# Scanning twelve instead of eight of 16 pairs of tiles in one run, with their old states added by TensorE

## Chip, cores and metric

One Trainium2 chip, one of its cores. The metric is the device time of one execution in microseconds; before the change it is 2045.2 us, the median of 3 runs (2042.56 to 2046.23).

## What is computed

The reference is one block of a network on an input of 2 batches, 1024 positions and 128 channels: a layer norm with scale and shift from a conditioning vector, a state-space layer whose output feeds back into its own inputs, a gated residual, and then a mixture of 12 experts with its own residual. The time goes into the state-space layer. It iterates a fixed point eight times and evaluates it once more, each time with a recurrence over all positions:

```
def step(h, inp):
    dt_t, u_t, b_t, c_t = inp
    h = jnp.exp(dt_t[:, :, None] * A) * h + (dt_t * u_t)[:, :, None] * b_t[:, None, :]
    y = jnp.einsum('bdn,bn->bd', h, c_t) + D * u_t
    return (h, y)
...
def fp_step(y_prev):
    x_tilde = (x - y_prev) @ W_mix.T + y_prev
    bc = _shift1(y_prev) @ W_bc.T
    Bt = bc_normalize(B0 + bc[..., :D_STATE])
    Ct = bc_normalize(C0 + bc[..., D_STATE:])
    y = _selective_scan(x_tilde, delta, A, Bt, Ct, D)
    return layer_norm(y)
y0 = jnp.zeros_like(x)
y_star = jax.lax.fori_loop(0, FP_ITERS, lambda i, y: y + STEP * (fp_step(y) - y), y0)
y = fp_step(y_star)
```

There are 256 inner channels and 16 states per channel, so 4096 independent recurrences for each batch and each of the nine evaluations.

## The kernel before, in words

The 1024 positions are cut into four chunks of 256 (c = 0 to 3). In a chunk the nine evaluations run in turn for both batches: 18 units u, of which even ones are batch 0 and odd ones batch 1. A unit's 4096 recurrences are 32 tiles of 128 rows and 256 positions. Two neighbouring tiles make a pair (0 to 15), four tiles a group g (0 to 7). Each engine has its own instruction stream, written out by hand; semaphores order the engines against each other. Units 1 to 16 of a chunk are a loop on every engine (eight rounds of two units).

For each group of a unit: ScalarE forms the products U = v * B (`v_times_b`, line 480). TensorE transposes them into a bank of PSUM, `ups`, four transposes a pair (`inputs`, line 1376); the four banks are a ring, so a pair's transposes wait for the scan four pairs earlier. VectorE scans (`scans`): h = decay * h + ups along the 256 positions, into `hring`. GpSimd (POOL) multiplies the group by the C tile (`multiply`, line 393) and copies the last column of each tile into `hcar` (line 396), the state with which the next chunk begins. TensorE sums over the states (`reduce`, line 1353), and the result goes through the chain of the layer norm: ScalarE copies it (line 556), TensorE turns it back (`back_y`, line 1394), VectorE takes statistics and a reciprocal (lines 861 to 871), ScalarE normalises (line 544), TensorE turns it (`forth_n`, line 1403), VectorE updates y (line 878). From the new y TensorE mixes the inputs of the batch's next unit (`mix_x`, `mix_bc`, `mix_y`, lines 1301, 1308, 1316), and VectorE takes them up (`bc_copy` at 820, sum at 827, reciprocal at 838, `v_mixed` at 843, `xd_in` at 847). While one batch is scanned, the other's chain runs between the scans.

The places of these steps are set by tables of numbers (`D_STATS` and so on for VectorE: after which tile a step stands; `P_BACK` and so on for TensorE: after which group and where in it). VectorE's steps stand after tiles 7, 8, 9, 13, 16, 18, 20, 20 and 23. Where two tiles are scanned in one run, a step that belongs after either of them stands after the run.

A pair can be scanned in one instruction of 512 positions (line 912) instead of two of 256 (line 922) if the second tile's first decay is zero, so that nothing of the first tile flows into it. In chunk 0 old states are zero, and 15 of 16 pairs go so (`PAIRS_0`). In later chunks the second tile's old state, times its first decay, must then come in through `ups`: VectorE forms these products once a chunk (`first_states`, line 1027, into `hca`) before it zeroes the decays (`restart`, line 1035); TensorE transposes them (`states_T`, line 1484), ScalarE copies them to `hcaT` (line 652), and in each unit from the chunk's second on TensorE adds, behind the third transpose of such a pair, one column (line 1382):

```
if state:
    pair = PAIRS.index(2 * g + k)
    r = pair % 4 * EV * NB + row
    one = ident[0:4 * EV * NB, r:r + 1] if isinstance(r, int) else ident[0:4 * EV * NB, bass.ds(r, 1)]
    last = MM(ups[:, bank, at:at + 1], hcaT[:, pair // 4, :], one, start=False, stop=True,
              skip_group_check=True)
```

In chunks 1 to 3 this is done for eight pairs, 0 to 3 and 12 to 15 (`PAIRS`). A chunk's first unit scans single tiles.

Of the kernel before, what the change touches and what calls it, by code (L numbers as in the profile page):

```python
# [19 lines left out]
ACT = mybir.ActivationFunctionType  # L20
AX = mybir.AxisListType

NB, L, DM = 2, 1024, 128
# [5 lines left out]
EV = 9  # L29
# [21 lines left out]
D_STATS, D_AGGR, D_NORM, D_UPDATE, D_COPY, D_SUM, D_INVERSE, D_INPUTS, D_DX = \  # L51
    (7, 8, 9, 13, 16, 18, 20, 20, 23)
PAIRS_0 = tuple(m for m in range(16) if m != 4)
PAIRS = (0, 1, 2, 3, 12, 13, 14, 15)


A_C, A_END, A_COPY, A_ROOT, A_NORM = (2, 4, 4, 5, 6)
# [11 lines left out]
def adaln_block_kernel(nc, hidden, WinT, WxT, Wdt9, AlogS, WbcT, WzyT, WmixT, chanT, WoutT,  # L69
                       Ws1, bs1T, Ws2, bs2, We1, be1T, We2, be2, Wr, br, cT, wmod, consts, out):  # L70
    ctx = ExitStack()
    with ctx:
        def sb(name, shape, dt=F32):
            return ctx.enter_context(nc.sbuf_tensor(name, shape, dt))
# [41 lines left out]
        decay = sb("decay", [128, NTILE // 2, NB, 2, T])  # L116
        yT = sb("yT", [128, NB, 2, T + 1])
        ylast = sb("ylast", [128, EV + 1, NB, 2])
        hcar = sb("hcar", [128, EV, NB, NTILE])
        hca = sb("hca", [128, 2, 4, EV, NB])  # L120
        hcaT = sb("hcaT", [4 * EV * NB, 2, 128])

        v = sb("v", [128, NB, NT, DI])
        xD = sb("xD", [128, NB, NT, DI])
# [25 lines left out]
        mm = ps("mm", [128, 2, 512])  # L150
# [42 lines left out]

        def states_before(c):

            return 2 * c + 4 * max(c - 1, 0)

        def alone(eng):

# [265 lines left out]
        def _(act):  # L465
            A = nc.scalar.activation
# [171 lines left out]
            def chunk(c, more):  # L638
                for n in range(8, 16):
                    decays(c, n)  # L640

                act.wait_ge(v_ok, c * UC + 1)
                act.wait_ge(bn_ok, c * UC + 1)
                for n in range(4):
                    for tt in range(NT):
                        last = A(U[:, 3, tt, :, 32 * n:32 * n + 32], v[:, 0, tt, :].rearrange("p (k d) -> p k d", k=8),
                                 ACT.Copy, scale=Bn[:, 0, tt, 12 + n:13 + n])
                last.then_inc(quarter, 4)

                def carry_out():  # L650
                    act.wait_ge(hca_T, c)
                    A(hcaT[:, :, :].rearrange("p k m -> p (k m)"), mm[0:4 * EV * NB, 1, 64:320], ACT.Copy).then_inc(hca_ok, 1)

                form(c * UC + 1, 1, carry_out if c else None)
                with act.Fori(0, EV - 1) as i:
                    u = c * UC + i * 2
                    n = c * (UC - 2) + i * 2 + 1
                    slot(u + 1, 1, i, n)
                    slot(u + 2, 0, i, n + 1)
                w = c * UC + UC - 2  # L660
                if more:
                    norm_in(c + 1)

                def ahead():

                    act.wait_ge(u_ok, (w + 1) * 16 + 8)
                    delta_in(c + 1)
                slot(w + 1, 1, EV - 1, last=True, nxt=False, ahead=ahead if more else None)
                head(1, EV - 1)
                for blk in range(2):  # L670
                    act.wait_ge(summed, (w + 1) * 8 + 7 + blk)
                    A(yTs[:, blk, :], yps[:, blk, 0:T], ACT.Copy).then_inc(y_ev, 1)
                if more:
                    xm_out(c + 1)
                root(w + 1)
                normalise(w + 1)
                y_final(w + 1, 1)
                if more:
                    c_tiles((c + 1) * UC, 0)
                for m in range(2):  # L680
                    act.wait_ge(z_mm, c * 2 + m + 1)
                    A(sT[:, m, :], yps[:, m, :], ACT.Silu).then_inc(z_silu, 1)
                if not more:
                    act.wait_ge(row_mm, 1)
                    A(rows[:, 0:2, :, :].rearrange("p k b d -> p (k b d)"), mm[:, 1, :], ACT.Copy).then_inc(row_sb, 1)
                    A(rows[:, 2, :, :].rearrange("p b d -> p (b d)"), mm[:, 0, 0:NB * DM], ACT.Copy).then_inc(row_sb, 1)
                if more:
                    c_out((c + 1) * UC, 0)
                    decay_start(c + 1)
# [91 lines left out]
            for c in range(NC):  # L781
                act.wait_ge(y_in[c], 32)
                for k in range(NTT):
                    x = c * NTT + k
# [5 lines left out]
        def _(dve):  # L790
            V = nc.vector
# [230 lines left out]
            def first_states(c):  # L1022

                dve.wait_ge(carried, c * UC * 8)
                for b in range(NB):
                    for x, m0 in enumerate((0, 12)):
                        V.tensor_tensor(
                            hca[:, x, :, 1 - b:EV, b],
                            hcar[:, 1 - b:EV, b, 2 * m0:2 * m0 + 8].rearrange("p i (m k) -> p m i k", k=2)[:, :, :, 1],
                            decay[:, m0:m0 + 4, b, 1, 0:1].to_broadcast([128, 4, EV - 1 + b]), ALU.mult).then_inc(hca_in, 1)  # L1030

            def restart(b, c):

                every = decay[:, :, b, 1, 0:1] if c == 0 else                     decay[:, :, b, 1, 0:1].rearrange("p (x m) o -> p x (m o)", x=4)[:, 0:4:3, :]
                V.memset(every, 0.0).then_inc(hca_in, 1)

            def chunk(c, more):
                pairs = PAIRS if c else PAIRS_0

                def states():  # L1040
                    dve.wait_ge(decay_ok, c * 16 + 16)
                    if c:
                        first_states(c)
                        dve.wait_ge(hca_in, states_before(c) + 4)
                    restart(1, c)
                scans(c * UC, 0, 0, True, first=c * 16,
                      after=mixed(c * UC + 1, 1, c * (UC - 1) + 1) + [(18, states)])
                dve.wait_ge(scanned, c * UC * 16 + 16)
                restart(0, c)
                dve.wait_ge(hca_in, states_before(c + 1))  # L1050
                with dve.Fori(0, EV - 1) as i:
                    u = c * UC + i * 2
                    m = c * (UC - 1) + i * 2 + 1

                    scans(u + 1, 1, i, False, after=chain(u, 0) + mixed(u + 2, 0, m + 1), pairs=pairs)
                    scans(u + 2, 0, i + 1, False, after=chain(u + 1, 1) + mixed(u + 3, 1, m + 2), pairs=pairs)
                w = c * UC + UC - 2
                if more:
                    ln1_stats(c + 1, True)
                after = chain(w, 0, last=True)  # L1060
                if more:
                    after = [(1, lambda: ln1_norm(c + 1, True)), (5, lambda: ln1_mod(c + 1))] + after
                scans(w + 1, 1, EV - 1, True, after=after, pairs=pairs)
                if more:
                    softplus(c + 1, 0, S_STATS)
                stats(w + 1)
                aggregate(w + 1)
                if more:
                    softplus(c + 1, S_STATS, S_NORM)
                normalise(w + 1)  # L1070
                if not more:
                    for k in range(NC - 1):
                        f_stats(k)
                if more:
                    norms_0(c + 1)
                    softplus(c + 1, S_NORM, S_UPDATE)
                    inverse((c + 1) * UC)
                if more:
                    softplus(c + 1, S_UPDATE, S_SILU)
                if more:  # L1080
                    first_drep(c + 1)

                dve.wait_ge(z_silu, c * 2 + 2)
                V.tensor_tensor(sT[:, :, :].rearrange("p k (b t) -> p k b t", b=NB),
                                sT[:, :, :].rearrange("p k (b t) -> p k b t", b=NB),
                                yT[:, :, :, 1:T + 1].rearrange("p b k t -> p k b t"), ALU.mult).then_inc(s_ok, 1)
                if more:
                    keep_h(c + 1)
                    first_inputs(c + 1)
                if not more:  # L1090
                    f_norm(0)
                dve.wait_ge(o_mm, c + 1)
                for b in range(NB):
                    V.tensor_scalar(gated[:, b * T:(b + 1) * T], yps[:, 0, b * T:(b + 1) * T], modT[:, 2, b:b + 1],
                                    None, ALU.mult).then_inc(o_sc, 1)
                residual(c, True)
# [117 lines left out]
            for q in range(4):  # L1214
                m = slice(8 * q, 8 * q + 8)
# [72 lines left out]
        def _(pe):  # L1288
# [179 lines left out]
            def chunk(c, more):  # L1468
# [9 lines left out]
                    pe.wait_ge(setup_dve, 4)  # L1478
                    mix(c * UC + 1, 1)
                def states_T():  # L1480
                    pe.wait_ge(hca_in, states_before(c) + 4)
                    pe.wait_ge(m_step, c * UC + 2)
                    for x in range(2):
                        last = TR(mm[0:4 * EV * NB, 1, 64 + 128 * x:192 + 128 * x],
                                  hca[:, x, :, :, :].rearrange("p m i b -> p (m i b)"), ident[:, :])
                    last.then_inc(hca_T, 1)
# [300 lines left out]
```

## Time and profile before

| what | before |
|---|---|
| runs | 2046.23, 2045.2, 2042.56 us |
| profiled execution | 2047.11 us, span 2045.3 us |
| mean granted TensorE clock | 0.968 |
| VectorE (DVE) busy | 1863.7 us, 91%, 3058 instructions |
| TensorE (PE) busy | 1716.6 us, 84%, 14448 matmuls |
| GpSimd (POOL) busy | 1587.5 us, 78% |
| ScalarE (ACT) busy | 1581.8 us, 77% |

The span runs from the first to the last instruction; the execution's own time is 1.8 us longer. Busy shares are means over the whole span, in which the four chunks take up the time to about 1843 us and the experts the rest. The matmuls overlap one another, so TensorE's busy time is not a measure of how near it is to its limit; waits and starts in the timeline tell that better.

### The profile page before, as it was taken

How to read it: one execution, taken by the hardware profiler on the slowest of the kernel's cores; microseconds unless marked ns; L12 is line 12 of the kernel's file. 1: busy time of each engine (PE TensorE's matmuls, PEld its weight loads, DVE VectorE, ACT ScalarE, POOL GpSimd, SP SyncE). 2: the span in 40 equal slices, each digit the busy share in tenths (PEclk: the TensorE clock that was granted, in tenths of full speed). 3: DMA queues.
4: the chain of work that ended last, by engine and by line, in shares of the span. 5: the costliest groups of instructions: out<-in, count | busy, mean ns of one | idle time of the engine just before them, and what ended most of it. 6: DMA issues, size and time to landing. Idle time of an engine off the chain costs nothing.

```text
span 2045.3 us, 46943 instructions
## 1 busy us (share of the span) xinstructions
PE 1716.6 (84%) x14448; PEld 1257.8 (61%) x14448; DVE 1863.7 (91%) x3058; ACT 1581.8 (77%) x4193; POOL 1587.5 (78%) x1294
## 2 busy tenths in 40 slices
PE   3788888887899889987898899887888998877984
PEld 2565665654666666655666666655666666655884
DVE  3899999998999999998999999987999999986565
ACT  2888888876888888867888888867888888862453
POOL 0799899884888888875788888874888888862674
PEclk7999999999999999989999999988999999997998
DMA  5000000000000000000000000000000000022113
GB/s 53 1 1 0 0 0 0 0 0 1 2 0 0 0 0 0 0 1 1 2 0 0 0 0 0 0 1 1 2 0 0 0 0 0 0 96 84 28 51 93
DMA packets 58450, 21.25 MB, mean 10 GB/s; under 512 B 38934, under 2 KB 54956, under 8 KB 58380
## 3 DMA queue, kind: packets, MB, share of 16 engines
q1 hardware_dynamic: 55628, 14.74, 3.3%
q0 software_dynamic: 2752, 5.64, 1.1%
q8 instruction: 36, 0.59, 0.1%
q14 instruction: 34, 0.28, 0.0%
HBM read 15.46 MB, written 4.92 MB: 10 GB/s over the span
## 4 chain that ended last, share of the span: by engine, by line
PE 29%; DVE 16%; POOL 12%; issue 9%; ACT 9%; DMA 1%; DVEq 1%; POOLq 0%; SPq 0%; ACTq 0%
PE ups L1376 11%; POOL gring L393 9%; DVE hring L912 7%; PE yps L1353 5%; PE mm L1316 4%; ACT U L480 4%; ACT nrm L544 2%; PE mm L1308 2%; DVE hring L922 2%; DVE U L973 1%; POOL y_rows L441 1%; PE ups L1382 1%; DVE xD L847 1%; POOL U L434 1%; ACT nmr L541 1%
## 5 line engine op out<-in xcount | busy, mean ns | idle before, releaser
L393 POOL TENSOR_TENSOR gring<-hring,crep 128x1024 f32<-128x1024 f32 x576 | 1364.4, 2369 | 236.4 <-DVE hring L922 148.1
L480 ACT ACTIVATE U<-v,Bn 128x256 f32<-128x256 f32 x2176 | 896.2, 498 | 0.0
L912 DVE TENSOR_TENSOR_SCAN hring<-decay,hcar,ups 128x512 f32<-128x512 f32 x663 | 793.6, 1259 | 15.6 <-PE ups L1376 13.6
L1376 PE MATMUL ups<-ident,U 128*128 128x128 f32 x4608 | 726.3, 283 | 14.0 <-ACT U L480 5.2
L1376 PEld LDWEIGHTS ups<-ident,U 128*128 128x128 f32 x4608 | 549.7, 149 | 221.2 <-issue 151.9
L922 DVE TENSOR_TENSOR_SCAN hring<-decay,hcar,ups 128x256 f32<-128x256 f32 x978 | 662.2, 728 | 11.9 <-ACT decay L526 10.0
L1353 PE MATMUL yps<-gring,sel 128*32 128x256 f32 x4608 | 373.0, 394 | 127.8 <-POOL gring L393 125.1
L1353 PEld LDWEIGHTS yps<-gring,sel 128*32 128x32 f32 x4608 | 91.9, 108 | 233.0 <-POOL gring L393 189.1
L1316 PE MATMUL mm<-imix,yT 128*128 128x256 f32 x544 | 129.0, 380 | 0.0
L204 POOL TENSOR_TENSOR U<-v,Bn 128x1024 f32<-128x1024 f32 x16 | 39.4, 2489 | 114.1 <-DVE v L843 114.1
L1382 PEld LDWEIGHTS ups<-ident,hcaT 72*128 72x128 f32 x816 | 124.6, 193 | 0.0
L1382 PE MATMUL ups<-ident,hcaT 72*128 (+1 forms) x816 | 115.3, 211 | 0.0
L396 POOL COPY hcar<-hring 128x4 f32 (+1 forms) x576 | 111.4, 193 | 0.0
L1316 PEld LDWEIGHTS mm<-imix,yT 128*128 128x128 f32 x544 | 98.1, 190 | 10.5
L1333 PE MATMUL mm<-ident,cexp 128*128 128x128 f32 x576 | 75.8, 275 | 27.6 <-ACT cexp L501 26.1
L556 ACT ACTIVATE yTs<-yps 128x256 f32<-128x256 f32 x136 | 51.0, 375 | 61.1 <-PE yps L1353 59.9
L501 ACT ACTIVATE cexp<-bcs,rn 128x512 f32<-128x512 f32 x144 | 94.9, 706 | 0.0
L498 ACT ACTIVATE Bn<-bcs,rn 128x16 f32<-128x16 f32 x144 | 36.5, 300 | 66.8 <-DVE rn L838 66.8
L1333 PEld LDWEIGHTS mm<-ident,cexp 128*128 128x128 f32 x576 | 65.5, 142 | 30.1 <-issue 20.3
L1394 PE MATMUL mm<-ident,yTs 128*128 128x128 f32 x288 | 48.4, 292 | 37.0 <-ACT yTs L556 34.7
L507 ACT ACTIVATE crep<-mm 128x512 f32<-128x512 f32 x144 | 76.1, 577 | 2.1 <-PE mm L1333 2.1
L1394 PEld LDWEIGHTS mm<-ident,yTs 128*128 128x128 f32 x288 | 31.1, 144 | 72.8 <-ACT yTs L556 63.0
(244 smaller groups left out, 2127.4 us busy)
## 6 DMA issues: line engine op xcount, KB each, us to landing
decay<-in_We SPq DMA_DIRECT2D x12, 384.0 KB, 7.3
decay<-in_We SPq DMA_DIRECT2D x12, 192.0 KB, 7.1
gring<-y_rows SPq DMA_DIRECT2D x8, 256.0 KB, 4.9
xmid<-in_hidden SPq DMA_DIRECT2D x8, 128.0 KB, 3.0
h_rows<-U SPq DMA_DIRECT2D x4, 256.0 KB, 2.3
out<-xmid SPq DMA_DIRECT2D x8, 128.0 KB, 1.9
U<-h_rows,nx POOLq DMA_INDIRECT x43, 2.8
y_rows<-U,nx POOLq DMA_INDIRECT x43, 2.3
```

Source lines behind the costliest of these rows:

```text
L393: nc.gpsimd.tensor_tensor(gring[:, g % 4, :, :], hring[:, g % 4, :, :], crep[:, b, q:q + 1, :].to_broadcast([128, 4, T]), ALU.mult).then_i ...
L396: nc.gpsimd.tensor_copy(car, hring[:, g % 4, :, T - 1]).then_inc(carried, 1)
L480: last = A(U[:, q, tt, :, 32 * n:32 * n + 32], v[:, b, tt, :].rearrange("p (k d) -> p k d", k=8), ACT.Copy, scale=Bn[:, b, tt, 4 * q + n:4 ...
L501: A(cexp[:, tt, :, :], bcs[:, tt, 1, :].rearrange("p (n o) -> p n o", o=1).to_broadcast([128, NS, 32]), ACT.Copy, scale=rn[:, tt, 1:2]).th ...
L912: V.tensor_tensor_scan(hring[:, g % 4, 2 * k:2 * k + 2, :].rearrange("p j t -> p (j t)"), decay[:, tile // 2, b, :, :].rearrange("p j t -> ...
L922: last = V.tensor_tensor_scan(hring[:, g % 4, j, :], decay[:, tile // 2, b, j % 2, :], ups[:, (2 * g + k) % 4, (j % 2) * T:(j % 2 + 1) * T ...
L1316: last = MM(mm[:, 0, tt * DI:(tt + 1) * DI], yT[:, b, k, 1 + 128 * tt:129 + 128 * tt], imix[:, k, :], start=False, stop=(k == 1), skip_gro ...
L1333: last = TR(mm[:, q // 2, (q % 2) * T + 128 * tt:(q % 2) * T + 128 * tt + 128], cexp[:, tt, 4 * q:4 * q + 4, :].rearrange("p n d -> p (n d ...
L1353: last = MM(yps[32 * j:32 * j + 32, g % 2, 0:T], sel[:, :], gring[:, g % 4, j, :], start=False, stop=(g // 2 == 3), skip_group_check=True)
L1376: last = MM(ups[:, bank, at:at + 128], U[:, q, tt, 4 * blk + j, :], ident[:, :], start=True, stop=not state, is_transpose=True, skip_group ...
L1382: last = MM(ups[:, bank, at:at + 1], hcaT[:, pair // 4, :], one, start=False, stop=True, skip_group_check=True)
L1394: last = TR(mm[:, 0, tt * DI + 128 * blk:tt * DI + 128 * blk + 128], yTs[:, blk, 128 * tt:128 * tt + 128], ident[:, :])
```

## The change

`PAIRS` becomes the three blocks of four pairs that begin at 0, 8 and 12, so pairs 8 to 11 (tiles 16 to 23, groups 4 and 5) are scanned in one run too in chunks 1 to 3. `hca`, `hcaT`, the products, the transposes and the copy grow from two blocks to three, the counts of the semaphore `hca_in` with them, and `restart` writes its zeros in two memsets, since the pairs no longer lie at one regular distance.

```diff
-PAIRS = (0, 1, 2, 3, 12, 13, 14, 15)
+BLOCKS = (0, 8, 12)
+PAIRS = tuple(m + k for m in BLOCKS for k in range(4))
...
-        hca = sb("hca", [128, 2, 4, EV, NB])
-        hcaT = sb("hcaT", [4 * EV * NB, 2, 128])
+        hca = sb("hca", [128, len(BLOCKS), 4, EV, NB])
+        hcaT = sb("hcaT", [4 * EV * NB, len(BLOCKS), 128])
...
         def states_before(c):
-            return 2 * c + 4 * max(c - 1, 0)
+            return 2 * min(c, 1) + (4 + NB * len(BLOCKS)) * max(c - 1, 0)
...
                     act.wait_ge(hca_T, c)
-                    A(hcaT[:, :, :].rearrange("p k m -> p (k m)"), mm[0:4 * EV * NB, 1, 64:320], ACT.Copy).then_inc(hca_ok, 1)
+                    A(hcaT[:, :, :].rearrange("p k m -> p (k m)"), mm[0:4 * EV * NB, 1, 64:64 + 128 * len(BLOCKS)], ACT.Copy).then_inc(hca_ok, 1)
...
-                    for x, m0 in enumerate((0, 12)):
+                    for x, m0 in enumerate(BLOCKS):
                         V.tensor_tensor(
...
             def restart(b, c):
-                every = decay[:, :, b, 1, 0:1] if c == 0 else                     decay[:, :, b, 1, 0:1].rearrange("p (x m) o -> p x (m o)", x=4)[:, 0:4:3, :]
-                V.memset(every, 0.0).then_inc(hca_in, 1)
+                for m in (slice(0, 4), slice(8, 16)) if c else (slice(0, 16),):
+                    V.memset(decay[:, m, b, 1, 0:1], 0.0).then_inc(hca_in, 1)
...
-                        dve.wait_ge(hca_in, states_before(c) + 4)
+                        dve.wait_ge(hca_in, states_before(c) + NB * len(BLOCKS))
...
                 def states_T():
-                    pe.wait_ge(hca_in, states_before(c) + 4)
+                    pe.wait_ge(hca_in, states_before(c) + NB * len(BLOCKS))
                     pe.wait_ge(m_step, c * UC + 2)
-                    for x in range(2):
+                    for x in range(len(BLOCKS)):
```

The lines of the changed kernel are one higher than those before from line 55 on. How instructions move shows best on TensorE in the loop of chunks 1 to 3, from pair 9 (the second half of group 4) to `mix_y`. Before (`hcaT` is the tile with the old states, `imix` the weights of `mix_y`, `wbc` those of `mix_bc`):

```order
L1376 MATMUL ups<-ident,U 128x128 x4
L1308 MATMUL mm<-wbc,yT 128x32 x4
L1351 REGISTER_ALU
L1353 MATMUL yps<-gring,sel 32x256 x4
L1371 REGISTER_ALU
L1376 MATMUL ups<-ident,U 128x128 x4
L1316 MATMUL mm<-imix,yT 128x256 x4
```

The same stretch with the change:

```order
L1377 MATMUL ups<-ident,U 128x128 x3
L1383 MATMUL ups<-ident,hcaT 128x1
L1377 MATMUL ups<-ident,U 128x128
L1309 MATMUL mm<-wbc,yT 128x32 x4
L1352 REGISTER_ALU
L1354 MATMUL yps<-gring,sel 32x256 x4
L1372 REGISTER_ALU
L1377 MATMUL ups<-ident,U 128x128 x3
L1383 MATMUL ups<-ident,hcaT 128x1
L1377 MATMUL ups<-ident,U 128x128
L1317 MATMUL mm<-imix,yT 128x256 x4
```

Pair 9 gets an add ahead of `mix_bc`, pair 10 one ahead of `mix_y`; pair 8, just ahead of this stretch, gets the same, and so does pair 11 behind it. No register instruction comes with them. A matmul of these rows that is no transpose runs in two passes and has two records in the trace.

On VectorE in the same loop, from tile 20 to xD, before (each ISA row loads a scan's address):

```order
L922 ISA
L922 SCALAR_TENSOR_TENSOR hring<-decay,hcar,ups 128x256
L838 RECIPROCAL rn<-sdb 128x4
L843 TENSOR_TENSOR v<-mm,delta 128x512
L922 ISA
L922 SCALAR_TENSOR_TENSOR hring<-decay,hcar,ups 128x256
L906 REGISTER_ALU
L922 ISA
L922 SCALAR_TENSOR_TENSOR hring<-decay,hcar,ups 128x256
L922 ISA
L922 SCALAR_TENSOR_TENSOR hring<-decay,hcar,ups 128x256
L847 TENSOR_TENSOR xD<-mm,Dbc 128x512
```

With the change:

```order
L913 ISA
L913 SCALAR_TENSOR_TENSOR hring<-decay,hcar,ups 128x512
L839 RECIPROCAL rn<-sdb 128x4
L844 TENSOR_TENSOR v<-mm,delta 128x512
L907 REGISTER_ALU
L913 ISA
L913 SCALAR_TENSOR_TENSOR hring<-decay,hcar,ups 128x512
L848 TENSOR_TENSOR xD<-mm,Dbc 128x512
```

The reciprocal and v stood after tile 20 and stand after the run of tiles 20 and 21; four scans became two here, and as many in group 4 ahead.

## Rows read from the trace of the kernel before

**Rows 1.** Costliest groups: busy us, mean ns of one, idle before.

```profile
L912 DVE TENSOR_TENSOR_SCAN hring<-decay,hcar,ups 128x512 f32<-128x512 f32 x663 | 793.6, 1259 | 15.6 <-PE ups L1376 13.6
L1376 PE MATMUL ups<-ident,U 128*128 128x128 f32 x4608 | 726.3, 283 | 14.0 <-ACT U L480 5.2
...
L922 DVE TENSOR_TENSOR_SCAN hring<-decay,hcar,ups 128x256 f32<-128x256 f32 x978 | 662.2, 728 | 11.9 <-ACT decay L526 10.0
```

**Rows 2.** Waits, 1000 to 1370 us: who waited for whom; total us, times, longest.

```profile
POOL gring L393 <- DVE hring L922: 38.1, 61, 1.7
...
PE yps L1353 <- POOL gring L393: 24.1, 46, 0.9
...
DVE hring L922 <- PE ups L1376: 0.8, 2, 0.6
```

**Rows 3.** Timeline of VectorE, chunk 2, one unit: start us, us, instruction.

```profile
1150.74 0.14 DVE L871 RECIPROCAL rs<-sd 128x2 f32<-128x2 f32 x1
1150.80 2.64 DVE L922 TENSOR_TENSOR_SCAN hring<-decay,hcar,ups 128x256 f32<-128x256 f32 x4
...
1158.93 0.67 DVE L843 TENSOR_TENSOR v<-mm,delta 128x512 f32<-128x512 f32 x1
1159.52 2.01 DVE L922 TENSOR_TENSOR_SCAN hring<-decay,hcar,ups 128x256 f32<-128x256 f32 x3
...
1162.03 9.48 DVE L912 TENSOR_TENSOR_SCAN hring<-decay,hcar,ups 128x512 f32<-128x512 f32 x8
...
1173.48 0.15 DVE L871 RECIPROCAL rs<-sd 128x2 f32<-128x2 f32 x1
```

**Rows 4.** Timeline of VectorE, chunk 0, the same step of two units.

```profile
250.63 0.13 DVE L871 RECIPROCAL rs<-sd 128x2 f32<-128x2 f32 x1
...
272.63 0.13 DVE L871 RECIPROCAL rs<-sd 128x2 f32<-128x2 f32 x1
```

**Rows 5.** Timeline of TensorE (PEld: weight loads), chunk 2, same unit, ahead of v.

```profile
1152.41 0.42 PEld L1403 LDWEIGHTS mm<-ident,nrm 128*128 128x128 f32 x4 [0.58 <-ACT nrm L544]
...
1154.08 1.09 PE L1376 MATMUL ups<-ident,U 128*128 128x128 f32 x8
...
1155.01 0.98 PE L1308 MATMUL mm<-wbc,yT 128*128 128x32 f32 x8
...
1156.48 0.42 PEld L1376 LDWEIGHTS ups<-ident,U 128*128 128x128 f32 x4 [0.41 <-issue]
...
1156.98 1.89 PE L1316 MATMUL mm<-imix,yT 128*128 128x256 f32 x8
```

**Rows 6.** Timeline of TensorE, chunk 2: group 6, pairs 12 and 13 with adds.

```profile
1159.81 0.55 PE L1376 MATMUL ups<-ident,U 128*128 128x128 f32 x3
1160.19 0.28 PE L1382 MATMUL ups<-ident,hcaT 72*128 x2
1160.33 0.63 PE L1376 MATMUL ups<-ident,U 128*128 128x128 f32 x4
1160.80 0.28 PE L1382 MATMUL ups<-ident,hcaT 72*128 x2
1160.94 0.31 PE L1376 MATMUL ups<-ident,U 128*128 128x128 f32 x1
1161.18 0.64 PE L1353 MATMUL yps<-gring,sel 128*32 128x256 f32 x8
```

**Rows 7.** Timeline of all engines, end of chunk 0: VectorE waits for a matmul.

```profile
501.40 0.66 PE L1592 MATMUL yps<-ident,nrm 128*128 128x128 f32 x4 [2.05 <-DVE nrm L1094]
...
502.10 0.69 DVE L1002 TENSOR_TENSOR xmid<-yps,xmid 128x512 f32<-128x512 f32 x1 [0.75 <-PE yps L1592]
```

**Rows 8.** Timeline of VectorE, first unit of chunk 1.

```profile
519.66 0.56 DVE L1027 TENSOR_TENSOR hca<-hcar,decay 128x32 f32<-128x32 f32 x4
...
530.00 0.07 DVE L1035 MEMSET decay<- 128x8 f32 x1
```

**Rows 9.** Timeline of VectorE, last unit of chunk 1.

```profile
918.41 2.45 DVE L912 TENSOR_TENSOR_SCAN hring<-decay,hcar,ups 128x512 f32<-128x512 f32 x2 [1.67 <-PE ups L1376]
```

## The prediction

> **What bounds the kernel now.** I read the profile in this order: the costliest groups, the waits in the middle of a late chunk, the timeline of VectorE over one unit, and the timeline of all engines just ahead of a wait that could turn up. (A unit is one batch's pass through 16 pairs of tiles; there are 18 in a chunk, 72 in all.) The groups show VectorE's scans in two sizes, 1259 ns for two tiles in one run and 728 ns for one tile [rows 1]. The waits between 1000 and 1370 us show who is late: POOL waits 38.1 us for the scans, TensorE 24.1 us for POOL, and VectorE next to nothing for TensorE (0.8 us) [rows 2]. So in the loop VectorE is the bound, and time taken from VectorE's row there is time taken from the span, until something else is late.
>
> The reciprocal at line 871 comes once a unit, so its distance is the period: 1150.74 to 1173.48, 22.74 us [rows 3]; in chunk 0, where 15 of 16 pairs are scanned in one run and no state is added, 250.63 to 272.63, 22.00 us [rows 4]. I found 22.74 to 22.77 between neighbours throughout the loops of chunks 1 to 3, and 22.00 to 22.01 in chunk 0's.
>
> **What a pair saves.** The mean durations mislead: 2 x 728 - 1259 = 197 ns, but neighbouring scans overlap in the trace. By their starts, one tile costs (2.01 - 0.73) / 2 = 0.64 us and a run of two (9.48 - 1.26) / 7 = 1.174 us [rows 1, 3], so a pair saves 1.28 - 1.174 = 0.106 us. The periods say the same: (22.74 - 22.00) / 7 = 0.106 [rows 3, 4]. Four more pairs: 0.42 us a unit. Units 1 to 17 of a chunk scan pairs so, in three chunks: 51 units.
>
> **What is added on TensorE, and where.** Each of the four pairs gets a matmul of one column against hcaT, in two passes. Its price stands in rows 6, where pairs 12 and 13 have one each: from the first to the last start of eight transposes with two adds 1160.94 - 1159.81 = 1.13 us; without adds 1.09 less one transpose's 0.28, so 0.81 [rows 1, 5]. That is 0.16 us an add, which I take: it is the same work by the same instructions. Below stands 0.14 (from an add's start to the next transpose, 1160.19 to 1160.33 [rows 6]); above, 0.22, if the start of the next group counts too: (1161.18 - 1159.81) - (1155.01 - 1154.08) = 0.44 for two [rows 5, 6].
>
> The new adds land in the densest piece of TensorE's program. Between ScalarE's normalised tile and VectorE's v (line 843) TensorE does, in order: forth_n at 1152.41, released by ScalarE; the mixing's first part; pairs 8 and 9; mix_bc; a reduction; half of group 5 (pair 10); and mix_y, 1156.98 for 1.89 us [rows 5]. v needs mix_y. mix_y's end is 1158.87 and v starts at 1158.93 [rows 3, 5]. What VectorE needs after a modelled end shows where it really waited for TensorE: 501.40 + 0.66 = 502.06, start 502.10, so 0.04 us [rows 7]. v could have started at 1158.91: **only 0.02 us to spare**, in every unit alike as the constant period shows.
>
> With the change, adds for pairs 8, 9 and 10 stand ahead of mix_y: 3 x 0.16 = 0.48 us later, counted from the reciprocal that starts this chain. VectorE wants v later too: five single scans ahead of v (tiles 16 to 20) become three runs, since the step now hangs on the pair of tiles 20 and 21: 3 x 1.174 - 5 x 0.64 = 0.32 us. The new wait is 0.48 - 0.32 - 0.02 = **0.14 us a unit**. Behind v everything on VectorE moves by it: the last pair, xD, eight runs, the next unit's statistics. Nothing gives it back, since VectorE has no other gap. The units that carry this step are 16 in a chunk (the last has no next unit to prepare), 48 in all: 48 x (0.42 - 0.14) = 13.4 us saved.
>
> The fourth add (pair 11) and the three ahead of it leave TensorE some 0.64 us late as it goes on to the reductions. I cost this at nothing: TensorE's waits for POOL, 24.1 us over 16 units or 1.5 a unit, take it up [rows 2]. If that cover were gone, the next things late would be the transposes of the next unit's first pairs, at up to 0.16 us a unit more (7.7 us).
>
> **The last units.** In chunks 1 and 2 VectorE waits there for TensorE's pairs (1.67 us before pair 12 [rows 9]) behind the next chunk's input work, so shorter scans only lengthen waits: nothing gained. In chunk 3 there is no such work: 0.4 us. **The first units.** Six products for hca in place of four: (0.56 - 0.20) / 3 = 0.12 us each by the four of today, 0.24 more; each of two restarts becomes two memsets, 0.07 more each [rows 8] (0.20 is one product's length, the end of a run of four). 0.38 a chunk, 1.1 in all; nothing at the least, if a wait covers it, and about 2 at most, if one more transpose and ScalarE's copy of three blocks lie on the path too. Both I take to be hidden, since ScalarE waits for VectorE's reciprocal there anyway. POOL's memset of hca is at the start, beside loads.
>
> **Sum.** 13.4 + 0.4 - 1.1 = 12.7 us. The profiled execution took 2047.1 us (span 2045.3), which is 1.9 above the median of the three runs; so 2034.4 for its like, and against the median 2045.2 - 12.7 = **2032.5 us**.
>
> By the rows an add's two loads are mostly hidden behind transposes. The Trainium skill (TensorE: Matmul & The Clock Gate, LDWEIGHTS) speaks against the change: a load takes its columns divided by 1.2 per ns, however few rows it has, so 107 ns for the 128 columns of hcaT, twice per add. As an estimate from that page, 0.21 us an add would make the wait 0.64 - 0.34 = 0.30 us and the sum 48 x 0.12 - 0.7 = 5.1 us; rows 6, where the same add costs 0.16, decide for less.
>
> **The rivals.** *A, no new wait.* The margin before v is larger than the modelled end of a matmul says, or an add costs under (0.32 + 0.02) / 3 = 0.11 us there. For it: chunk 0 runs the whole order at 22.00 without waiting. Against: all rows for an add lie at 0.14 or more. Saved: 48 x 0.42 + 0.4 - 1.1 = 19.5, so 2025.7 us.
>
> *B, each pass costs a whole transpose's step.* That is 0.81 / 7 = 0.116 us, twice, 0.23 an add [rows 5], if nothing overlaps as it does in rows 6, because mix_bc and mix_y want their own weights next. Wait 0.70 - 0.34 = 0.36, gain 0.06 a unit: 48 x 0.06 - 0.7 = 2.2, so 2043.0 us: no difference. The Trainium skill's rule on loads (same page and section) is this mechanism at the page's price, 2040.1 us by the estimate above.
>
> *C, slower.* At the head of a group TensorE's load queue stands 0.41 us on "issue" ahead of transposes [rows 5]; an add takes its column by a register. If an add ahead of mix_y broke the run of issue like that, 3 x 0.41 = 1.23 us would come ahead of v: wait 0.89, each unit 0.47 longer, 48 x 0.47 + 0.7 = 23.3, so 2068.5 us. It decides above (0.42 + 0.34) / 3 = 0.25 us an add. Against: no register instruction stands ahead of the new adds (the order above shows it), and rows 6 show no such gap.
>
> **How the numbers follow.** Forecast 0.65, A 0.17, B 0.10, C 0.08. The forecast's own range is 2029.6 (0.14 an add: wait 0.08) to 2041 (0.22: wait 0.32). The ends of chunks 1 and 2, with waits like the 1.67 us, may move by 2 us either way when their timing shifts. The range of 2024 to 2040 takes in A and nearly all of the forecast, and leaves out B and C. A measurement of this kernel can tell about 0.2% (4.1 us) from no change. Faster by more: forecast and A, 0.82; within: B, 0.10; slower: C, 0.08.
>
> **What would show it.** Right: 867 long scans (204 more), 408 more records of passes of the add, a period near 22.46 us in the loops of chunks 1 to 3, with a gap of about 0.14 us before v released by TensorE's mix_y, and none elsewhere; chunk 0 unchanged at 22.00. A period of 22.32 without gap is A; 22.68 is B; over 22.74 with a gap near 0.9 is C. Wrong in another way: the gap sits before the copy at line 820 or the statistics, or POOL no longer waits for scans.

## The result and the profile after

The changed kernel takes 2042.24 us (median of 20 runs, 2037.93 to 2047.16), the kernel before 2047.6 us in the 20 runs beside it. The ratio is 0.9977, with a 95% interval of 0.997 to 0.9984: about 4.7 us faster (2047.6 x 0.0023), where 12.7 were forecast. 2032.5 us and the range to 2040 were too low; of the cases, rival B's 2043.0 us comes nearest. Part of the distance is the base: the forecast started from the 2045.2 us of three runs, and the twenty have 2047.6, 2.4 us more.

The costliest groups of the changed kernel (columns as in [rows 1]):

```profile
L913 DVE TENSOR_TENSOR_SCAN hring<-decay,hcar,ups 128x512 f32<-128x512 f32 x867 | 1052.0, 1261 | 20.9 <-PE ups L1377 17.6
...
L923 DVE TENSOR_TENSOR_SCAN hring<-decay,hcar,ups 128x256 f32<-128x256 f32 x570 | 386.4, 725 | 11.1 <-ACT decay L527 10.0
...
L1383 PE MATMUL ups<-ident,hcaT 72*128 (+1 forms) x1224 | 173.0, 210 | 0.0
```

The counts are those of the forecast: 204 more long scans, 408 fewer short ones, 408 more passes of the add. So the saving was made, and something took most of it back.

The waits between 1000 and 1370 us of the changed kernel (columns as in [rows 2]):

```profile
POOL gring L394 <- DVE hring L913: 24.5, 33, 2.1
...
POOL gring L394 <- DVE hring L923: 22.4, 33, 1.7
...
PE yps L1354 <- POOL gring L394: 13.7, 46, 0.5
```

TensorE's wait for POOL fell from 24.1 to 13.7 us [rows 2], 0.65 us a unit. POOL still waits for scans, now for both sizes. VectorE's list of waits names nothing new in the loop, though one is there; the timeline has to be read for it. One unit of chunk 2 in the timeline of all engines, VectorE and TensorE alone:

```profile
1151.56 0.13 DVE L872 RECIPROCAL rs<-sd 128x2 f32<-128x2 f32 x1
...
1158.33 1.89 PE L1317 MATMUL mm<-imix,yT 128*128 128x256 f32 x8
...
1160.01 0.15 DVE L839 RECIPROCAL rn<-sdb 128x4 f32<-128x4 f32 x1
1160.06 0.49 PE L1377 MATMUL ups<-ident,U 128*128 128x128 f32 x3
...
1160.26 0.69 DVE L844 TENSOR_TENSOR v<-mm,delta 128x512 f32<-128x512 f32 x1
...
1160.38 0.28 PE L1383 MATMUL ups<-ident,hcaT 72*128 x2
...
1160.53 0.31 PE L1377 MATMUL ups<-ident,U 128*128 128x128 f32 x1
...
1160.98 1.28 DVE L913 TENSOR_TENSOR_SCAN hring<-decay,hcar,ups 128x512 f32<-128x512 f32 x1
...
1174.22 0.14 DVE L872 RECIPROCAL rs<-sd 128x2 f32<-128x2 f32 x1
```

The period is 1174.22 - 1151.56 = 22.66 us, 0.09 less than the 22.75 that most units took before. Two things stand between this and the 22.32 that VectorE's own work would give. First, v: mix_y ends at 1158.33 + 1.89 = 1160.22, and v starts at 1160.26, the same 0.04 us behind a matmul as in [rows 7]. Behind the reciprocal at 1160.01 it could have started 0.07 us later, as it did in VectorE's timeline of the kernel before, whose v starts at 1158.93 [rows 3]:

```profile
1158.86 0.16 DVE L838 RECIPROCAL rn<-sdb 128x4 f32<-128x4 f32 x1
```

That is a wait of 1160.26 - 1160.08 = 0.18 us. Second, the scan behind v: it starts 1160.98 - 1160.26 = 0.72 us after v, where [rows 3] had 1159.52 - 1158.93 = 0.59, a loss of 0.13 us. The chain of waits of the same stretch of the changed kernel (start, us, what; pieces in order of time) says what it stood for:

```profile
1158.49 1.73 PE mm L1317 x8
1160.22 0.33 PE ups L1377 x3
1160.55 0.12 PE ups L1383 x2
1160.66 0.18 PE ups L1377
1160.85 0.03 issue
1160.87 0.06 DVEq L913
1160.93 0.05 issue
1160.98 0.10 DVE hring L913
```

TensorE goes from mix_y straight to the transposes of pair 11 and its add, and the scan of pair 11 starts when these are done, some 0.13 us after their end (1160.85 to 1160.98), with the setting of the scan's address (DVEq, VectorE's sequencer) between the two. This 0.13 us is the time from one engine to the other, and another quantity than the loss behind v of the same size. The two losses, 0.18 + 0.13 = 0.31, are most of the 0.34 us.

### The profile page after: what moved, and what is told of

It reads as the page before. It is cut to its first block, busy times and chain, and to the rows that moved or that the text cites. A ratio compares the mean times of both kernels' runs of the same rounds, so it can differ in the third digit from the quotient of the medians.

```text
span 2044.2 us, 47381 instructions
## 1 busy us (share of the span) xinstructions
PE 1753.0 (86%) x14859; PEld 1299.1 (64%) x14859; DVE 1852.8 (91%) x2866; ACT 1583.7 (77%) x4193; POOL 1588.8 (78%) x1294
## 4 chain that ended last, share of the span: by engine, by line
PE 23%; issue 17%; DVE 16%; POOL 10%; ACT 8%; DVEq 2%; DMA 1%; POOLq 0%; ACTq 0%; SPq 0%
DVE hring L913 8%; PE ups L1377 7%; POOL gring L394 7%; PE mm L1317 4%; ACT U L481 4%; PE yps L1354 3%; ACT nrm L545 2%; PE mm L1309 2%; PE ups L1383 1%; DVE hring L923 1%; POOL y_rows L442 1%; DVE U L974 1%; POOL U L435 1%; ACT nmr L542 1%; DMA U<-h_rows,nx 1%
## 5 line engine op out<-in xcount | busy, mean ns | idle before, releaser
L913 DVE TENSOR_TENSOR_SCAN hring<-decay,hcar,ups 128x512 f32<-128x512 f32 x867 | 1052.0, 1261 | 20.9 <-PE ups L1377 17.6
L1377 PE MATMUL ups<-ident,U 128*128 128x128 f32 x4608 | 763.7, 285 | 13.5 <-ACT U L481 5.0
L1377 PEld LDWEIGHTS ups<-ident,U 128*128 128x128 f32 x4608 | 571.9, 153 | 220.3 <-issue 170.9
L923 DVE TENSOR_TENSOR_SCAN hring<-decay,hcar,ups 128x256 f32<-128x256 f32 x570 | 386.4, 725 | 11.1 <-ACT decay L527 10.0
L1383 PEld LDWEIGHTS ups<-ident,hcaT 72*128 72x128 f32 x1224 | 186.8, 193 | 0.0
L1383 PE MATMUL ups<-ident,hcaT 72*128 (+1 forms) x1224 | 173.0, 210 | 0.0
```

Of the source, the lines that this page charges most:

```text
L913: V.tensor_tensor_scan(hring[:, g % 4, 2 * k:2 * k + 2, :].rearrange("p j t -> p (j t)"), decay[:, tile // 2, b, :, :].rearrange("p j t -> ...
L923: last = V.tensor_tensor_scan(hring[:, g % 4, j, :], decay[:, tile // 2, b, j % 2, :], ups[:, (2 * g + k) % 4, (j % 2) * T:(j % 2 + 1) * T ...
L1377: last = MM(ups[:, bank, at:at + 128], U[:, q, tt, 4 * blk + j, :], ident[:, :], start=True, stop=not state, is_transpose=True, skip_group ...
```

## The experiments

Theory: TensorE's adds delay two things that VectorE waits for, mix_y (adds of pairs 8, 9, 10) and the transposes of pair 11 behind it. Rivals were that long scans gain nothing in this place, that each add costs the same wherever it stands, that the second gap is VectorE's queue starting up after a wait, and that TensorE's order has an effect of its own. What tells them apart is the period, which varies by a few hundredths of a us within a kernel. The total times are given with their ratio, and its 95% interval, to the kernel before run beside them (2046.37 us for the first four, 2046.72 for the last two). The first three leave the old states of some pairs out of the output, and the sixth counts those of two pairs double.

**Without the adds of pairs 8 to 11**

```diff
-                            state = row is not None and j % 2 and tt == 0 and 2 * g + k in PAIRS
+                            state = row is not None and j % 2 and tt == 0 and 2 * g + k in PAIRS and 2 * g + k not in (8, 9, 10, 11)
```

> The changed kernel without TensorE's adds for pairs 8 to 11; their old states are left out of the output, all else is done. Theory (TensorE's adds hold up mix_y and the transposes of pair 11, and VectorE waits for both): nothing is left to wait for, period in the loops of chunks 1 to 3 falls from 22.66 to 22.32 us, v starts 0.07 us after its reciprocal; total 48 x 0.34 = 16 us below the changed kernel, about 2026 us. Rival (the third block of long runs is itself no faster on VectorE in this place): the period stays at 22.66.

Two units' reciprocals in VectorE's timeline:

```profile
1144.79 0.13 DVE L872 RECIPROCAL rs<-sd 128x2 f32<-128x2 f32 x1
...
1167.10 0.13 DVE L872 RECIPROCAL rs<-sd 128x2 f32<-128x2 f32 x1
```

22.31 here, 22.32 in most units; v starts 0.07 us after its reciprocal. 2028.4 us, ratio 0.9918 (0.9901 to 0.9934). The adds are what took the gain back, and the long scans are as fast here as elsewhere.

**Only the add of pair 11**

```diff
-                            state = row is not None and j % 2 and tt == 0 and 2 * g + k in PAIRS
+                            state = row is not None and j % 2 and tt == 0 and 2 * g + k in PAIRS and 2 * g + k not in (8, 9, 10)
```

> The changed kernel without the adds for pairs 8, 9 and 10 (their old states are left out); only pair 11's, behind mix_y, stays. Theory: mix_y ends 0.53 us earlier, the add of 0.16 us behind it then delays nothing that is waited for; period 22.32 us, about 2026 us. Rival (every add costs the same wherever it stands, 0.34 / 4 = 0.085 us of the period): 22.40 us, about 2030 us.

```profile
1144.20 0.13 DVE L872 RECIPROCAL rs<-sd 128x2 f32<-128x2 f32 x1
...
1166.52 0.13 DVE L872 RECIPROCAL rs<-sd 128x2 f32<-128x2 f32 x1
```

22.32 (VectorE's timeline again), not 22.40; 2027.09 us, ratio 0.9904 (0.9888 to 0.9921). So the add of pair 11 costs nothing when mix_y and pair 11's transposes come in time, and an equal price for every add is ruled out.

**Without the add of pair 11**

```diff
-                            state = row is not None and j % 2 and tt == 0 and 2 * g + k in PAIRS
+                            state = row is not None and j % 2 and tt == 0 and 2 * g + k in PAIRS and 2 * g + k != 11
```

> The changed kernel without the add for pair 11 alone (its old states are left out); 8, 9 and 10 stay. Theory (pair 11's scan waits for its own transposes behind mix_y): v still waits 0.18 us, pair 11's scan no longer 0.13 us; period 22.53 us, about 2036 us. Rival 1 (the 0.13 us behind v is VectorE's queue starting up again after a wait): 22.66 us, about 2042 us. Rival 2 (every add costs the same): 22.57 us.

The same stretch of the timeline:

```profile
1145.60 0.14 DVE L872 RECIPROCAL rs<-sd 128x2 f32<-128x2 f32 x1
...
1154.05 0.16 DVE L839 RECIPROCAL rn<-sdb 128x4 f32<-128x4 f32 x1
1154.10 0.60 PE L1377 MATMUL ups<-ident,U 128*128 128x128 f32 x4
...
1154.30 0.69 DVE L844 TENSOR_TENSOR v<-mm,delta 128x512 f32<-128x512 f32 x1
1154.91 1.27 DVE L913 TENSOR_TENSOR_SCAN hring<-decay,hcar,ups 128x512 f32<-128x512 f32 x1
...
1168.14 0.13 DVE L872 RECIPROCAL rs<-sd 128x2 f32<-128x2 f32 x1
```

v still waits (0.25 us behind its reciprocal instead of 0.07, so 0.18), and the scan behind it follows after 0.61 us instead of 0.72 (0.57 in the fourth experiment, where v does not wait). The period is 22.54 here, 22.53 or 22.54 almost throughout; 2036.78 us, ratio 0.9956 (0.9939 to 0.9974). So v's wait alone, and transposes that are late without an add, cost the scan at most 0.04 us. The add of pair 11 is worth 0.12 us of the period (22.66 - 22.54), though by the second experiment it costs nothing when the transposes are not late.

**One reduction moved behind pair 11, all work done**

```diff
-                        reduce(u, g - 2)
+                        late = row is not None and after.get(P_MIX)
+                        if not (late and g == 4):
+                            if late and g == 5:
+                                reduce(u, 2)
+                            reduce(u, g - 2)
```

> The changed kernel, all work done, with one reduction of TensorE (group 2, four matmuls, about 0.57 us) moved from ahead of pair 10 to behind pair 11 in the loops of chunks 1 to 3. Theory: mix_y and pair 11 come 0.57 us earlier, more than the 0.18 and 0.13 us that are waited for; period 22.32 us, the whole 0.42 us of four pairs gained, about 2026 us. Rival (TensorE's amount of work, not its order, sets the period): 22.66 us, about 2042 us.

```profile
1163.21 0.13 DVE L872 RECIPROCAL rs<-sd 128x2 f32<-128x2 f32 x1
...
1169.28 1.89 PE L1317 MATMUL mm<-imix,yT 128*128 128x256 f32 x8
...
1171.65 0.14 DVE L839 RECIPROCAL rn<-sdb 128x4 f32<-128x4 f32 x1
1171.72 1.07 PE L1354 MATMUL yps<-gring,sel 128*32 128x256 f32 x16
1171.72 0.65 DVE L844 TENSOR_TENSOR v<-mm,delta 128x512 f32<-128x512 f32 x1
...
1172.29 1.26 DVE L913 TENSOR_TENSOR_SCAN hring<-decay,hcar,ups 128x512 f32<-128x512 f32 x1
```

These are rows of the timeline of all engines. The mixing's mix_y starts 6.07 us after the unit's reciprocal rather than 6.77 and ends 0.55 us before v wants it; both gaps are gone, and the two reductions run together later (1171.72). The period is 22.32 (22.31 to 22.35) in the loops: the whole 0.42 us of four pairs. 2024.7 us, ratio 0.9898 (0.9882 to 0.9915): the lowest median of all, with all work done, on the same instructions in another order.

**The same move in the kernel before** (the same diff)

> The kernel before, all work done, with the same reduction moved behind pair 11 in the loops of chunks 1 to 3. Theory (before the change VectorE waits for nothing, so an earlier mix_y is worth nothing): period 22.75 us as before, total within 0.2% of the kernel before. Rival (moving the reduction is a gain of its own, and the 0.34 us that it brought the changed kernel have nothing to do with the adds): period 22.41 us, 16 us faster.

VectorE's timeline, two reciprocals, and its v with mix_y from the timeline of all engines:

```profile
1129.47 0.15 DVE L871 RECIPROCAL rs<-sd 128x2 f32<-128x2 f32 x1
...
1152.21 0.16 DVE L871 RECIPROCAL rs<-sd 128x2 f32<-128x2 f32 x1
...
1157.79 1.89 PE L1316 MATMUL mm<-imix,yT 128*128 128x256 f32 x8
...
1160.42 0.66 DVE L843 TENSOR_TENSOR v<-mm,delta 128x512 f32<-128x512 f32 x1
```

22.74, as before; ratio 1.0002 (0.9992 to 1.0012). Here mix_y is done 0.74 us before v and it is worth nothing: the move has no gain of its own.

**The adds of pairs 8 and 9 issued twice**

```diff
-                                last = MM(ups[:, bank, at:at + 1], hcaT[:, pair // 4, :], one, start=False, stop=True,
-                                          skip_group_check=True)
+                                for again in range(2 if pair // 4 == 1 and pair % 4 < 2 else 1):
+                                    last = MM(ups[:, bank, at:at + 1], hcaT[:, pair // 4, :], one, start=False,
+                                              stop=again == (1 if pair // 4 == 1 and pair % 4 < 2 else 0), skip_group_check=True)
```

> The changed kernel with the adds of pairs 8 and 9 issued twice, so that these old states count double in the output. Theory (each add ahead of mix_y goes into the period in full): two more adds of 0.16 us, period 22.66 + 0.31 = 22.97 us, total 48 x 0.31 = 15 us above the changed kernel, about 2057 us. Rival (part of the adds is hidden, and the loss comes from elsewhere): 22.66 to 22.80 us, at most 2049 us.

From the chain of waits of one unit:

```profile
1165.64 0.54 PE ups L1377 x3
1166.18 0.34 PE ups L1384 x4
1166.52 0.49 PE ups L1377 x4
1167.02 0.34 PE ups L1384 x4
```

The same unit in VectorE's timeline:

```profile
1162.30 0.14 DVE L872 RECIPROCAL rs<-sd 128x2 f32<-128x2 f32 x1
...
1168.38 0.23 DVE L821 TENSOR_TENSOR bcs<-mm,xm 128x64 f32<-128x64 f32 x1 [0.15 <-PE mm L1309]
...
1171.44 0.69 DVE L844 TENSOR_TENSOR v<-mm,delta 128x512 f32<-128x512 f32 x1 [0.18 <-PE mm L1317]
...
1185.40 0.14 DVE L872 RECIPROCAL rs<-sd 128x2 f32<-128x2 f32 x1
```

The period is 23.11 us (23.10 here), 0.45 more than the 22.66 of the changed kernel instead of 0.31; 2063.56 us, ratio 1.0079 (1.0062 to 1.0096). v starts 9.14 us behind the unit's reciprocal, 0.44 later than in the changed kernel (8.70). So the extra adds do go into the period in full, as the theory has it; the price was off. Two passes alone between transposes take 0.12 us in the chain, four take 0.34: an add behind an add costs 0.22 us, and two of them 0.44. Not all of it shows at v: the doubled adds stand ahead of mix_bc too, and the copy at line 821 now waits for that (6.08 us behind the reciprocal, against 5.85 in the changed kernel), a wait that the changed kernel does not have.

## Why the forecast was wrong

- *VectorE is the bound, and a pair saves 0.106 us.* Right: with nothing to wait for, the period is 22.32 us, 0.43 below 22.75, where four times 0.106 is 0.42 (first, second and fourth experiment).
- *A new wait before v, on mix_y.* Right in place and mechanism, a little small in size: 0.18 us for 0.14. v is wanted 8.52 us after the unit's reciprocal (1160.08 - 1151.56), 0.33 later than before, where 0.32 was forecast; but mix_y starts 0.53 us later (6.77 against 6.24 us), not 0.48, so an add ahead of it costs 0.18 us and not 0.16. The wait of 0.18 for 0.14 makes 1.9 us over 48 units.
- *The fourth add costs nothing, since TensorE's waits for POOL take it up.* This is the step that failed. TensorE's waits for POOL did shrink, by 0.65 us a unit, and behind pair 11's scan nothing is late: from there to the next reciprocal it is 13.24 us (1174.22 - 1160.98), as much as in the fourth experiment (22.32 - 8.51 - 0.57). But I looked past the instruction between: pair 11's scan now follows v at once, where before tile 21 lay between, and pair 11's transposes come straight behind mix_y. Late by the same 0.53 us and with an add of their own, they hold up the scan by 0.13 us, 6.2 us over 48 units; the third experiment gets 0.12 of it back by leaving this one add out. The next thing to be late was not the next unit's first pairs, which the prediction named in case that cover were gone, but this pair. In chunk 0, whose order the prediction named in favour of rival A, the same scan follows v after 0.58 us in most units of the changed kernel; no adds stand there.
- *Sum.* 48 x (22.75 - 22.66) = 4.3 us in the loops, where I had 13.4; 6.2 and 1.9 of the missing 9.1 are the two items above. The last 1.0, 0.02 us a unit, comes of measuring the two losses against the kernel before, which has another instruction behind v. Against the fourth experiment's unit, which has the same instructions and no wait, v comes 8.70 instead of 8.51 us behind the reciprocal and the scan 0.72 instead of 0.57 us behind v: 0.19 + 0.15 are the whole 0.34. With the terms of the next item, 4.3 + 0.1 - 1.0 = 3.4 us, near the lower end of the 3.3 to 6.1 us that the ratio's interval allows.
- *The other terms.* The way from one chunk's last reciprocal to the next chunk's first unit grew from 58.02, 58.02 and 59.11 to 58.28, 58.32 and 59.53 us, 1.0 in all for the 1.1 forecast. Chunk 3's last unit gave 0.12 us (20.65 to 20.53) for 0.4: the chain of waits up to its end runs over POOL's products, before and after, and not over scans.
- *The rivals.* A was wrong: the margin of 0.02 us was real. C did not happen. B's sum was the nearest, though not its mechanism, so that is luck: it had 0.36 us ahead of v at 0.23 an add, where 0.18 us at 0.18 an add were measured, and nothing behind v.

By the Trainium skill (TensorE: Matmul & The Clock Gate, LDWEIGHTS) an add's two loads would take 0.21 us, as an estimate from its figure per load. The rows of before [rows 6] and the changed kernel have less for an add between transposes, 0.16 and 0.18 us; for adds back to back, the sixth experiment's 0.22 us agrees. The 5.1 us that the prediction worked out from this figure for the whole change comes nearest to the measured 4.7, again by luck: it put 0.30 us ahead of v and nothing behind it.

## What to carry to other kernels

When a change shortens the engine that bounds a loop, go along its next instructions one by one and ask of each where its input is produced and how early; here the instruction behind the suspected wait cost most of what the forecast had missed. A margin of 0.02 us in a period that hardly varies means that the second engine is next, so whatever is added ahead of that point is paid for in full unless something else moves behind it. Work that nobody waits for yet (here a reduction of 0.57 us, wanted much later) is what to move: that turned 0.09 us a unit into 0.42.

## What had not been expected of the hardware

- An add of two passes costs 0.16 to 0.18 us between transposes (rows 6; 0.53 us for three in the changed kernel) and 0.22 us behind another such add (sixth experiment).
- A scan in a loop, whose address is set after its wait, starts 0.13 us after the matmul that releases it (chain above); v, ahead of which no address is set, 0.04 us.
- The ends of chunks 1 and 2 (the two last reciprocal distances together) moved by more than the chunk's starts: 54.90 and 55.46 us before, 56.79 and 56.31 in the changed kernel's profile, 54.00 and 53.91 with the reduction moved. The granted clock differed with them. The same two stretches in the changed kernel, in the one with the moved reduction, and in the fifth experiment's, which is the kernel before with the moved reduction (busy us of TensorE's matmuls and weight loads, VectorE, ScalarE and POOL with their numbers, then the mean granted clock):

```profile
877.84:934.63 56.79, 51.64 (x354) 35.51 (x353) 48.24 (x72) 35.43 (x86) 37.29 (x30) 0.85 0.00 0
1332.84:1389.15 56.31, 51.21 (x354) 35.12 (x353) 48.30 (x73) 35.30 (x86) 37.24 (x30) 0.85 0.00 0
```

```profile
872.34:926.34 54.00, 47.70 (x355) 32.80 (x353) 47.84 (x73) 35.17 (x86) 36.38 (x30) 0.94 0.00 0
1319.42:1373.33 53.91, 47.68 (x355) 32.74 (x353) 47.79 (x73) 35.17 (x86) 36.37 (x30) 0.94 0.00 1
```

```profile
878.30:935.01 56.71, 50.31 (x338) 33.89 (x337) 48.81 (x81) 35.39 (x86) 37.22 (x30) 0.85 0.00 1
1334.15:1388.45 54.30, 46.54 (x339) 31.34 (x337) 48.51 (x81) 35.18 (x86) 36.34 (x30) 0.94 0.00 1
```

The numbers of matmuls are the same within one in the first two kernels, and the time is 2.6 us apart per chunk end. With 1.0 for 2.4 GHz and 0.5 for 1.2 GHz, a mean of 0.85 over 56.8 us is some 17 us at the lower level, and 0.94 over 54 us some 6 to 7. The changed kernel's profiled execution, with 2046.0 us the second slowest of its twenty, had two long ends. The fifth experiment has a long end with a clock of 0.85 and a short one with 0.94 in one execution, and no third block. So long ends come without the change too, and these profiles don't show that the change makes them; what decides between the two is not shown. The forecast had left 2 us either way for it.
